# Exponents of the tiles between a sequence's two halves: from a matmul of differences to ScalarE with a bias

## The diff under test

The differences of the across tiles leave TensorE. The cumulative sums that they need (float32, relative to the end of the first half) are stored to DRAM, loaded back broadcast to all partitions (`across`, 512 KB a group and sequence), and ScalarE computes exp(-(row) + bias), with a bias per partition (`cs_tok`, the early tokens' sums turned once by TensorE), two instructions of 128 x 128 a step. They are issued one step ahead, behind the oldest taps; for a group's first step, and for all steps of the last group, ahead of the other exponential. The own tiles of a step fill one PSUM bank, and steps take two banks in turn, so that a step's differences wait for the exponential of two steps before. The load of cs_l for a later sequence waits for the exponential in place of the matmul. The output weights have one buffer in place of two: they are loaded into `wo_nw` when the group before has used it, and scaled in place by GpSimd in the third step of their group, no longer at the end of the group before. VectorE's preparation of the rows has five steps fewer.

```diff
-        cs_l_dram = nc.dram_tensor("cs_l_dram", (BATCH, NPART, 2, HEADS // 2, BLK), BF16, kind="Internal").ap()
+        cs_l_dram = nc.dram_tensor("cs_l_dram", (BATCH, NPART, 2, HEADS // 2, SEQ), BF16, kind="Internal").ap()
         cs_s_dram = nc.dram_tensor("cs_s_dram", (BATCH, NPART, HEADS, SEQ), BF16, kind="Internal").ap()
 
 
+        cs_x_dram = nc.dram_tensor("cs_x_dram", (BATCH, HEADS, P), F32, kind="Internal").ap()
         x_hi = sb("x_hi", [P, KT, TOK], F32R)
...
-        cs_l = [sb(f"cs_l{k}", [ROWS, PAIRS, 3, 2, P], BF16) for k in range(2)]
+        cs_l = [sb(f"cs_l{k}", [ROWS, PAIRS, 2, 2, P], BF16) for k in range(2)]
         cs_s = [sb(f"cs_s{k}", [ROWS, PAIRS, 2, P], BF16) for k in range(2)]
+        across = [sb(f"across{k}", [P, HG, P]) for k in range(2)]
+        cs_tok = sb("cs_tok", [P, 2, 2 * HEADS])
         mix_all = sb("mix_all", [P, MIXES, 2 * BLK])
...
-        def pair_banks():
-
-            return lmat[:, :, :].rearrange("p a c -> p (a c)")[:, 0:2 * BLK]
+        def pair_bank(q):
+
+            return lmat[:, q % 2, :]
...
                 sp.dma_start(cs_s_dram[b0:b0 + 2, :, :, :].rearrange("b k h l -> h b k l"),
                              neg_s[r0:r0 + HEADS, :, :, :]).then_inc(cs_stored, 16)
...
+                sp.dma_start(cs_x_dram[b0:b0 + 2, :, :].rearrange("b h l -> h b l"),
+                             cs2[r0:r0 + HEADS, :].rearrange("h (b l) -> h b l", b=2)).then_inc(cs_stored, 16)
+            sp.wait_ge(cs_stored, CS_STORES * 16)
...
-            cs_l_rows = cs_l_dram.rearrange("b k i p (c l) -> b i k (p c) l", c=3)
+            cs_l_rows = cs_l_dram.rearrange("b k i p (c l) -> b i k (p c) l", c=2)
...
-            load_cs(0, 0)
-            load_cs(0, 1)
+            def load_across(g, b):
+                h = slice(HG * g, HG * g + HG) if isinstance(g, int) else bass.ds(HG * g, HG)
+                sp.dma_start(across[b % 2][:, :, :].rearrange("p h l -> p (h l)"),
+                             cs_x_dram[b, h, :].rearrange("h l -> (h l)").partition_broadcast(P)) \
+                    .then_inc(across_loaded[b % 2], 16)
+
+            for b in range(2):
+                load_cs(0, b)
+                load_across(0, b)
 
             def step(g, k, weights, next_group):
                 def turn_cs(b):
 
                     if b < 2 or next_group:
-                        sp.wait_ge(l_ready, QS * g + PAIRS * (b + 1))
+                        sp.wait_ge(exp_done, QS * g + PAIRS * (b + 1))
                         if b < 2:
                             load_cs(g, b + 2)
+                            load_across(g, b + 2)
                         else:
                             load_cs(g + 1, b - 2)
+                            load_across(g + 1, b - 2)
 
...
                 if next_group:
                     sp.wait_ge(gated, 1 + BATCH * g)
                     sp.dma_start(dnw[1 - k][:, :, :], d_norm[g + 1]).then_inc(dnw_loaded[1 - k], 16)
-                    sp.wait_ge(wo_scaled, g + 1)
-                    sp.dma_start(wo_raw[:, :, :], w_out[g + 1]).then_inc(wo_loaded, 16)
                 for b in range(1, BATCH):
                     turn_cs(b)
                     if b == 2 and weights:
                         sp.wait_ge(w_lo_done, 2 * g + 4)
                         load_weights(g + 2, 1)
+                if next_group:
+                    sp.wait_ge(misc_ready, misc_no(g, "oa", BATCH - 1) + 1)
+                    sp.dma_start(wo_nw[:, :, :], w_out[g + 1]).then_inc(wo_loaded, 16)
...
             def differences(g, q):
 
-                banks = pair_banks()
                 b, p = q // PAIRS, q % PAIRS
                 if p == 0:
                     pe.wait_ge(cs_loaded[b % 2], 64 * (2 * g + b // 2 + 1))
-                if q >= 1 or not isinstance(g, int) or g >= 1:
-                    pe.wait_ge(exp_done, QS * g + q)
+                if q == 0 and not (isinstance(g, int) and g == 0):
+                    pe.wait_ge(exp_done, QS * g)
+                if q >= 2:
+                    pe.wait_ge(exp_done, QS * g + q - 1)
                 l_rows, s_rows = cs_l[b % 2], cs_s[b % 2]
-                pe.matmul(banks[:, 0:2 * SEQ], lhsT=s_rows[:, p, 0, :],
-                          rhs=l_rows[:, p, 0:2, :, :].rearrange("r c i l -> r (c i l)"), start=True, stop=True)
-                pe.matmul(banks[:, 2 * SEQ:2 * BLK], lhsT=s_rows[:, p, 1, :],
-                          rhs=l_rows[:, p, 2, :, :].rearrange("r i l -> r (i l)"), start=True, stop=True) \
-                    .then_inc(l_ready, 1)
+                for c in range(2):
+                    mm = pe.matmul(pair_bank(q)[:, c * SEQ:(c + 1) * SEQ], lhsT=s_rows[:, p, c, :],
+                                   rhs=l_rows[:, p, c, :, :].rearrange("r i l -> r (i l)"), start=True, stop=True)
+                mm.then_inc(l_ready, 1)
 
...
+            pe.wait_ge(v_step, CS1_STEPS)
+            for i in range(2):
+                mm = pe.transpose(yps[1][:, i * P:(i + 1) * P], cs1[:, i * SEQ:i * SEQ + P], ident[:, :])
+            mm.then_inc(dt_ps, 1)
             open_group(0, 0)
...
+            def across_tiles(g, q, mix_free):
+
+                b, p = q // PAIRS, q % PAIRS
+                if p == 0:
+                    act.wait_ge(across_loaded[b % 2], 16 * (2 * g + b // 2 + 1))
+                act.wait_ge(y_ready, mix_free)
+                for i in range(2):
+                    h = HEADS * (b // 2) + HG * g + 2 * p + i
+                    h = slice(h, h + 1) if isinstance(g, int) else bass.ds(h, 1)
+                    act.activation(mix[q % MIXES][:, 1, i, :], across[b % 2][:, 2 * p + i, :], ACT.Exp,
+                                   bias=cs_tok[:, b % 2, h], scale=-1.0)
+
             def exponential(g, q):
 
                 act.wait_ge(l_ready, QS * g + q + 1)
-                act.wait_ge(y_ready, QS * g + (q + 1 if q else MIXES))
-                pair = pair_banks()
-                act.activation(mix_all[:, q % MIXES, :], pair, ACT.Exp, scale=-1.0).then_inc(exp_done, 1)
+                act.activation(mix[q % MIXES][:, 0:3:2, :, :], pair_bank(q).rearrange("p (c i l) -> p c i l", c=2, i=2),
+                               ACT.Exp, scale=-1.0).then_inc(exp_done, 1)
...
                     b, p = q // PAIRS, q % PAIRS
                     if q >= 1:
                         first_taps(q - 1)
+                    if q == 0:
+                        across_tiles(g, 0, QS * g + MIXES)
                     exponential(g, q)
                     if q >= 1:
                         oldest_taps(q - 1)
+                    if q < QS - 1:
+                        across_tiles(g, q + 1, QS * g + q + 2)
...
-                    act.wait_ge(l_ready, QS * g + q + 1)
-                    act.wait_ge(y_ready, QS * g + MIXES + (q - 2 if q else 0))
-                    act.activation(mix_all[:, q % MIXES, :], pair_banks(), ACT.Exp, scale=-1.0).then_inc(exp_done, 1)
+                    across_tiles(g, q, QS * g + MIXES + (q - 2 if q else 0))
+                    exponential(g, q)
...
+                if (what, i) == ("s", XT):
+                    act.wait_ge(dt_ps, 4)
+                    act.activation(cs_tok[:, :, :].rearrange("p a h -> p (a h)"), yps[1][:, 0:SEQ], ACT.Copy) \
+                        .then_inc(cs_tok_set, 1)
...
-                    blocks = part_l[:, :, part, :].rearrange("h b (c l) -> h b c l", c=3)
-                    own, across = blocks[:, :, 0:3:2, :], blocks[:, :, 1, :]
-                    a, a2 = (cs1v, cs2v) if part == 0 else (restv, rest2v)
+                    own, a = part_l[:, :, part, :], cs1b if part == 0 else restb
                     if i % 2 == 1:
                         counted(dve.tensor_copy(own, a))
-                        counted(dve.tensor_copy(across, a2))
                     else:
-                        counted(dve.tensor_scalar(neg_s[:, :, part, :].rearrange("h b (c l) -> h b c l", c=2), own,
-                                                  -1.0, None, ALU.mult))
+                        counted(dve.tensor_scalar(neg_s[:, :, part, :], own, -1.0, None, ALU.mult))
                         if part < NPART - 1:
-                            counted(dve.tensor_tensor(restv, a, own, ALU.subtract))
-                            counted(dve.tensor_tensor(rest2v, a2, across, ALU.subtract))
+                            counted(dve.tensor_tensor(restb, a, own, ALU.subtract))
...
             def scale_out_weights(g, k, loads):
                 pool.wait_ge(dnw_loaded[k], 16 * (loads + 1))
                 pool.wait_ge(wo_loaded, 16 * g + 16)
-                pool.tensor_tensor(wo_nw[:, :, :], wo_raw[:, :, :],
+                pool.tensor_tensor(wo_nw[:, :, :], wo_nw[:, :, :],
                                    dnw[k][:, 1, :].unsqueeze(2).to_broadcast([P, XT, DM]),
                                    ALU.mult).then_inc(wo_scaled, 1)
...
                     b = (q - 1) // PAIRS - 1
                     if q in LATE_TILES:
```

(36 more changed lines are left out.)

## What the kernel has to compute

```python
proj = einsum('bld,pd->blp', hidden_states, W_in)      # gate, x, B, C, dt
hbc = silu(causal_conv1d(hbc, conv_w) + conv_b)        # 4 taps
dt = softplus(dt + dt_bias)
A_cs = cumsum(dt * -exp(A_log))                        # per head, along the tokens
Lmat = exp(A_cs[l] - A_cs[s]) for s <= l, else 0       # decay
Y = ((C @ B.T) * Lmat) @ (x * dt) + D * x              # chunks and carried states of the
                                                       # reference are this sum over all s <= l
g = Y * silu(gate)
out = (g * rsqrt(mean(g * g, per group) + EPS) * norm_weight) @ W_out.T
x1 = layernorm(x + out);  x2 = layernorm(x1 + experts(x1))
```

## Where the time went without the edit

| | |
|---|---|
| time, median of 3 runs | 665.04 us (664.23 to 665.38) |
| the profiled execution: its own time, span | 665.68 us, 663.9 us |
| TensorE matmul busy | 609.0 us (92%) |
| VectorE busy | 453.4 us (68%) |
| ScalarE busy | 394.9 us (59%) |
| GpSimd busy | 432.0 us (65%) |
| DMA moved | 25.81 MB |
| TensorE between 320 and 480 us | 152.5 us of 160, granted clock 1.00 |

### One profiled run, no edit

One profiled execution on the slowest core, in us unless ns is written; L12 is line 12 of the kernel. 1 busy time (PEld: TensorE's weight loads), 2 busy tenths in 40 slices (PEclk: granted clock), 3 DMA queues, 4 the chain that ended last, 5 costly groups with the idle time before them and its releaser, 6 DMA issues.

```text
span 663.9 us, 10987 instructions
## 1 busy us (share of the span) xinstructions
PE 609.0 (92%) x3485; PEld 430.1 (65%) x3485; DVE 453.4 (68%) x766; ACT 394.9 (59%) x532; POOL 432.0 (65%) x373
## 2 busy tenths in 40 slices
PE   3987999999998999999998999999999999989986
PEld 1655567855786567855676557865677567757655
DVE  6796985299724985289734985289735985287845
ACT  4876655666565655666566655766566654752422
POOL 4264899459971799548981799548982899514401
PEclk9998999999998999999999999999999999999979
DMA  8320201020000201020010201020010102900001
GB/s 276 98 64 2 76 3 43 0 75 5 8 37 3 77 3 42 1 74 5 1 43 3 77 3 42 0 75 4 2 43 2 34 3 50 207 5 1 1 0 64
DMA packets 13704, 25.81 MB, mean 39 GB/s; under 512 B 6276, under 2 KB 9732, under 8 KB 13264
## 3 DMA queue, kind: packets, MB, share of 16 engines
q1 hardware_dynamic: 13360, 23.77, 12.8%
q10 hardware_dynamic: 288, 1.31, 0.5%
HBM read 22.21 MB, written 2.03 MB: 37 GB/s over the span
## 4 chain that ended last, share of the span: by engine, by line
POOL 30%; issue 29%; PE 26%; DVE 10%; ACT 2%; DMA 1%; POOLq 1%; SPq 0%; DVEq 0%; ACTq 0%
PE proj L480 10%; POOL y_all L1497 9%; POOL conv L1471 8%; PE misc L571 7%; POOL sq_half L1505 5%; POOL w_lo L1485 4%; DVE conv L1059 2%; PE proj L605 2%; POOL rstd L1513 1%; DMA conv<-xT 1%; POOL sq_sum L1508 1%; POOL wo_nw L1460 1%; PE misc L552 1%; DVE mix_all L1161 1%; DVE mix_all L1088 1%
## 5 line engine op out<-in xcount | busy, mean ns | idle before, releaser
L1471 POOL TENSOR_TENSOR conv<-conv,shifted 128x506 f32<-128x506 f32 x96 | 160.3, 1672 | 121.2 <-DVE conv L1059 120.9
L1088 DVE TENSOR_TENSOR mix_all<-mix_all,score 128x768 f32<-128x768 f32 x112 | 122.5, 1094 | 55.3 <-ACT mix_all L915 55.0
L480 PE MATMUL proj<-x_hi,w_hi 128*128 128x512 f32 x264 | 117.1, 443 | 14.6 <-DVE conv L1059 12.5
L915 ACT ACTIVATE mix_all<-lmat 128x768 f32<-128x768 f32 x112 | 90.3, 807 | 45.3 <-PE lmat L523 45.2
L1059 DVE SCALAR_TENSOR_TENSOR conv<-proj,taps,conv 128x510 f32<-128x510 f32 (+1 forms) x152 | 112.7, 742 | 2.7
L571 PE MATMUL misc<-wo_nw,y_all 128*128 128x256 f32 x448 | 104.4, 383 | 3.9 <-DVE score L1079 3.9
L480 PE MATMUL proj<-x_hi,w_lo 128*128 128x512 f32 x264 | 104.8, 397 | 0.0
L480 PE MATMUL proj<-x_lo,w_hi 128*128 128x512 f32 x264 | 104.1, 394 | 0.0
L871 ACT ACTIVATE conv<-proj,taps 128x512 f32<-128x512 f32 x76 | 58.9, 775 | 69.7 <-PE proj L480 69.5
L571 PEld LDWEIGHTS misc<-wo_nw,y_all 128*128 128x128 f32 x448 | 83.4, 190 | 20.8 <-DVE score L1079 7.1
L1497 POOL TENSOR_TENSOR y_all<-y_all,gate 128x256 f32<-128x256 f32 x112 | 96.0, 864 | 0.0
(11 more groups left out here) (217 smaller groups left out, 991.1 us busy)
## 6 DMA issues: line engine op xcount, KB each, us to landing
w_raw<-w_in SPq DMA_DIRECT2D x14, 640.0 KB, 4.4
wo_raw<-w_out SPq DMA_DIRECT2D x8, 512.0 KB, 4.4
conv<-w_v SPq DMA_DIRECT2D x4, 512.0 KB, 8.4
w_raw<-w_o SPq DMA_DIRECT2D x4, 512.0 KB, 15.9
w_raw<-w_in ACTq DMA_DIRECT2D x2, 640.0 KB, 7.1
conv<-xT SPq DMA_DIRECT2D x2, 512.0 KB, 7.4
acc<-x_rows SPq DMA_DIRECT2D x1, 1024.0 KB, 7.2
cs_l<-cs_l_dram SPq DMA_DIRECT2D x64, 9.0 KB
```

The source lines that it names most:

```text
L480: mm = pe.matmul(unit_bank(n, u), lhsT=w[:, j, k, :], rhs=x[:, k, half * HALF:(half + 1) * HALF], start=(i == 0), stop=(i == len(parts) - 1))
L915: act.activation(mix_all[:, q % MIXES, :], pair, ACT.Exp, scale=-1.0).then_inc(exp_done, 1)
L1088: dve.tensor_tensor(mix[q % MIXES][:, :, :, :], mix[q % MIXES][:, :, :, :], score[b % 2][:, :].rearrange("p (c l) -> p c l", c=3).unsqueez ...
L1471: pool.tensor_tensor(dst, dst, src, ALU.add).then_inc(conv_done, 1)
```

## Measured

The kernel now needs 1.6% more time.

The change makes the kernel slower: 673.88 us in the median (673.33 to 677.26, 4 runs) against 664.63 us (661.75 to 665.38, 4 runs), a ratio of 1.0158 with a 95% interval of 1.0113 to 1.0203. 656 us was forecast.

A forecast was written before the change was run, and what follows sets the result against it. TensorE was taken to set the pace inside a group: 14 us less, about 4 us lost to GpSimd and VectorE, 2 us to opening pairs, 1 us won in the last group, about 9 us less: 656 us, 650 to 664 for eight in ten.

The forecast's parts named there:

- TensorE sets the pace inside a group: Inside a group of sixteen pairs, TensorE limits: at work 152.5 of 160 us from 320 to 480 us, matmuls without a gap.
- 14 us less for the kernel: Difference matmuls on TensorE: two of 256 columns save about 0.11 us a pair, 14 us over 128 pairs.
- GpSimd catches up: After the 1.9 us scaling moves to a group's third step, GpSimd uses gaps near 0.65 us in several pairs to recover.
- 4 us in all for GpSimd and VectorE: Part of TensorE's gain turns into waiting inside the groups: about 4 us lost to GpSimd and VectorE.
- lie in idle time: ScalarE's added 0.29 us a pair stands in its idle time of 0.5 to 1.6 us in most pairs.
- 2 us to the opening pairs: At a group's first pair the across tiles stand in front of the exponential; 2 us lost.
- expected to win 1 us: In the last group, two banks in turn remove a wait for the exponential, winning 1 us.
- The strongest way to the other side: GpSimd does not catch up: half of 1.9 us delays each of seven tails, TensorE's gain is waited away, about 672 us.

## Afterwards

### Why the prediction was wrong

**The main cause.** The change is slower because of two things that came with its single output weight buffer and not with its arithmetic, while the TensorE time that it saves was not the limit. With the expert weights sent off ahead of the wait for the single output weight buffer, the kernel took 669.6 us and no longer 673.9; with GpSimd's scaling also put where GpSimd idles, it took 662.8 us, a ratio of 0.9951 to the kernel before. By the ratios the first is worth 6.4 us and the second 7.4 (uncertain by some 3.5 and 2.3 us), together more than the whole loss of 10.5 us (1.58 per cent). ScalarE's added exponentials cost something too, 5 us at the groups' openings alone. That was measured with the expert weights early and the scaling where the change has it; no run combined it with the scaling in idle time, so how far the two overlap is open.

**"TensorE sets the pace inside a group": this is the step that failed first.** It was read from TensorE's 152.5 busy us in 160 and from matmuls without a gap, and it turned 0.11 us less of difference matmuls a step into 14 us less for the kernel. The size of the saving was about right, 0.12 us a step (0.43 to 0.31 us), but it is not worth 14 us: with the across columns taken out of the difference matmul alone, nothing else changed, the kernel took 664.9 against 665.3 us. VectorE is the engine without slack in the first half of a group's steps (4.7 to 5.0 of every 5 us busy from 135 to 165 us before, 4.9 to 5.0 after), and GpSimd behind that (4.9 to 5.0 of every 5 us from 165 to 180 us). With the across tiles left out of VectorE's multiplication, 20 us of its busy time, the kernel took 656.6 us, 8.7 less; GpSimd's additions beside it shortened by 24.5 us in the same run, so the share of each in the gain is open. TensorE waits for VectorE's taps, the convolution's multiplications, for 12.5 us in sum before, and for 18.6 us when TensorE alone had less to do. That the wait before is so short suggests that the two engines are nearly matched.

**"GpSimd catches up": right about GpSimd, wrong about the price.** The prediction moved the scaling of the output weights, 1.9 us, into a group's third step and allowed 4 us in all for GpSimd and VectorE. GpSimd did catch up: two additions later it again idled for 0.64 us for VectorE, as long as with the scaling out of the way. But VectorE's multiplication beside the scaling took 1.47 us in place of 0.95, and VectorE has no gap there to lose them in: its later multiplications in the group all come 0.5 us later. The Trainium skill, SBUF — State Buffer, section "SBUF: two separate sides", says that VectorE and GpSimd share a pair of ports as an exclusive lock, for which VectorE contends with a GpSimd instruction that reads SBUF when both its own inputs lie in SBUF, and that the one that starts later is blocked until the other's instruction is through. The trace agrees: the multiplication, with both inputs in SBUF, ends 0.83 us after the scaling's end, little less than the 0.95 us that it takes alone, and VectorE's taps, which read PSUM, keep their 1.52 us beside the scaling. 0.5 us in seven groups is 3.5 us; the runs gave 7.4. The rest probably goes with TensorE's clock.

**TensorE's clock was in no term of the sum.** In the change as it is, a wait of TensorE for VectorE of 1.73 us from 295 us on is followed by matmuls of 0.63 us in place of 0.39 (granted clock 0.73 from 295 to 300 us, so part of the time at 1.2 GHz), and that group takes 74.7 us where its like take 73.4. With the scaling in GpSimd's idle time the longest such wait was 1.2 us, no second group of a pass was longer than 72.9 us (the loop works off two groups a pass), and the mean granted clock of the timed runs was 0.98 in the median, against 0.975 with the expert weights early alone. That the clock makes up the whole rest is inferred, as only one execution of each has a trace.

**ScalarE's work does not all lie in idle time.** It was forecast to, but for 2 us at the openings. Two across exponentials hold ScalarE for 0.69 us, not the estimated 0.5. At a group's opening that costs time: with the expert weights early, the kernel took 664.5 us without them in the first step and 669.6 with them, and a second group of a pass with the clock up 72.85 against 73.4 us. "2 us to the opening pairs" was about 5 (uncertain by some 3). Behind a loop head ScalarE's gap grew from 2.5 to 4.4 us, and was gone when all across exponentials were left out; that kernel took 659.7 us, 9.9 less. How the 5 us or so beyond the openings divide between the loop heads and the other steps, where nothing was forecast, was not measured apart.

**The last group was expected to win 1 us and lost 6.3.** The prediction had no term for what stands behind the moved wait in SyncE's queue. The wait for the end of the group before, at 575.9 us, held back 4 MB of expert weights that had gone off at 560 us, TensorE then waited 3.0 us and ScalarE 5.2 us for rows that came behind them, and TensorE's clock fell to 0.61.

**The strongest way to the other side** was that GpSimd does not catch up with the scaling and delays each of seven group tails, for about 672 us. It had the right event and, by luck, its size, 7 us against 7.4, but not the way: TensorE's gain was wholly waited away, but on VectorE, and GpSimd did catch up. TensorE's wait for the sums of squares at the tails did not grow: it was 2.7 us in sum before and after. That 672 lies near the measured 673.9 us is luck too, as most of the loss in the profile, 6.3 of 8 us, came from the last group.

### What to carry to other kernels

When two engines are nearly matched, a dense row of matmuls does not say which of them limits: look at the wait between them and ask which of the two has idle time of its own, or take work from each alone, and check that nothing else got shorter with it. An instruction moved into another engine's idle time has a price where it holds something that a busy engine needs, so compare the durations of that engine's instructions beside it. A wait moved in a queue moves all that stands behind it: list the transfers behind it and what they will run against.

### What the runs showed of the hardware that was not expected

- The idle gap of ScalarE at the head of a loop pass was 2.5 and 2.2 us before, 4.4 to 4.6 us with two more instructions in each step, and none with these left out and the exponential shorter. TensorE's own gap there stayed between 2.0 and 2.6 us. The number of activations alone does not explain it, as there are as many before as in the last case; the cause is open.
- GpSimd's addition of 128 x 506 takes 1.26 to 1.29 us when no multiplication of VectorE runs beside it and 1.93 us when one started just before it, so the blocking seems to work both ways.
- A wait of TensorE of 1.73 us inside a dense stretch was followed by the lower clock in one group of the changed kernel, at a price of 1.3 us (74.7 against 73.4 us), and waits of 1.7 us in other groups of it were not. The run without the across exponentials in the first step, with the same waits, was hit in two of its three second groups of a pass (clock 0.68 from 145 to 150 us). In the traces of the kernel before and of the one with the scaling in idle time, where TensorE never waited over 1.3 us for VectorE's taps, no second group of a pass was hit.
